# Token embedding of a vision tower: unrolled steps, one statistics instruction a tile, two buffers of rows, the sigmoid factor on its own semaphore

### What does this kernel compute?

```python
x_flat = transpose(x.reshape(2, 64, 4096), (0, 2, 1))
base_out = einsum('blc,ec->ble', silu(x_flat), W_base) + b_base
spline = sigmoid(x_flat[..., None] * bases)            # three bases a channel
h = base_out + einsum('blk,ek->ble', spline.reshape(2, 4096, 192), W_spline) + b_spline
...
def _layernorm(x, axis=-1, eps=1e-05):
    m = mean(x); v = var(x)
    return (x - m) / sqrt(v + eps)
h = h + attn(_layernorm(h), ...)                       # attn divides by the row norm, times g
h = h + ffn(_layernorm(h), ...)
```

### What was edited?

Per step, VectorE's seven dependent statistics instructions (sum, mean, subtract, square, sum, mean, copy) become eight `bn_stats`, one a tile, that give mean and sum of squared deviations of each tile's even and odd elements; one short addition of the two means; and one subtraction that makes `XC`. The variance of all 64 tiles is made by four short instructions after the last step. The rows `hT` have two buffers, and the copy of step n waits for the transposes of step n - 2 in place of n - 1. The first sigmoid waits for `factor` alone, which is loaded first, behind a warm-up activation of one column. TensorE waits for `wtok` alone, VectorE for the biases and `g`. The loops of TensorE, GpSimd and VectorE are written out.

```diff
...
     W = 1024
     WT = W // P
-    STEPS = SEQ // W
+    HALF = W // 2
+    STEPS = BATCH * SEQ // W
     with ExitStack() as ctx:
         m = Scope(nc, ctx, "tok")
-        x2 = m.sb("x2", [P, BATCH, SEQ])
+        x2 = m.sb("x2", [P, BATCH * SEQ])
         wtok = m.sb("wtok", [P, 2, C])
         factor = m.sb("factor", [P, 2])
+        warm = m.sb("warm", [P, 1])
         biases = m.sb("biases", [P, 2, C])
         bias = m.sb("bias", [P, C])
         g = m.sb("g", [P, 1])
         feat = m.sb("feat", [P, 2, 2, W])
-        square = m.sb("square", [P, WT, C])
-        sums = m.sb("sums", [P, WT])
-        mean = m.sb("mean", [P, WT])
+        moments = m.sb("moments", [P, TILES, 6])
+        means = m.sb("means", [P, TILES])
+        apart = m.sb("apart", [P, TILES])
+        spread = m.sb("spread", [P, TILES])
         var = m.sb("var", [P, TILES])
         shifted = m.sb("shifted", [P, TILES])
         root = m.sb("root", [P, 2, TILES])
         inv = m.sb("inv", [P, TILES])
...
-        hT = m.sb("hT", [C, 2, W // 2])
+        hT = m.sb("hT", [C, 2, 2, HALF])
         pH = m.ps("pH", [P, 2, 512])
-        pC = m.ps("pC", [C, 2, 512])
-
+        pC = m.ps("pC", [C, 2, HALF])
+
+        factor_in = m.sem("factor_in")
         weights_in = m.sem("weights_in")
-        x_in = [m.sem(f"x_in{n}") for n in range(BATCH * STEPS)]
+        biases_in = m.sem("biases_in")
+        x_in = [m.sem(f"x_in{n}") for n in range(STEPS)]
         sigmoids_made = m.sem("sigmoids_made")
         silu_made = m.sem("silu_made")
         hT_ready = m.sem("hT_ready")
         hT_made = m.sem("hT_made")
         h_ready = m.sem("h_ready")
-        h_free = m.sem("h_free")
+        h_made = m.sem("h_made")
+        moments_made = m.sem("moments_made")
+        means_made = m.sem("means_made")
         var_made = m.sem("var_made")
         roots_made = m.sem("roots_made")
         dve_chain = m.sem("dve_chain")
-
-        pe_gate, dve_gate = m.sem("pe_gate"), m.sem("dve_gate")
         block = ctx.enter_context(nc.Block())
...
         @block.sync
         def _(sp):
-            for n in range(BATCH * STEPS):
-                b, own = n // STEPS, slice(n % STEPS * W, (n % STEPS + 1) * W)
+            for n in range(STEPS):
+                b, first = divmod(n * W, SEQ)
                 for half in (0, C):
-                    sp.dma_start(x2[half:half + C, b, own], d["x"][b, :, own]).then_inc(x_in[n], 16)
+                    sp.dma_start(x2[half:half + C, own(n)], d["x"][b, :, first:first + W]).then_inc(x_in[n], 16)
             next_weights.load(sp)
 
         @block.scalar
         def _(act):
+            act.dma_start(factor[:], d["tok_factor"]).then_inc(factor_in, 16)
             act.dma_start(wtok[:], d["wtok"]).then_inc(weights_in, 16)
-            act.dma_start(factor[:], d["tok_factor"]).then_inc(weights_in, 16)
-            act.dma_start(biases[:, 0, :], d["b_base"].partition_broadcast(P)).then_inc(weights_in, 16)
-            act.dma_start(biases[:, 1, :], d["b_spline"].partition_broadcast(P)).then_inc(weights_in, 16)
-            act.dma_start(g[:], d["g"].partition_broadcast(P)).then_inc(weights_in, 16)
-            act.wait_ge(weights_in, 80)
+            act.dma_start(biases[:, 0, :], d["b_base"].partition_broadcast(P)).then_inc(biases_in, 16)
+            act.dma_start(biases[:, 1, :], d["b_spline"].partition_broadcast(P)).then_inc(biases_in, 16)
+            act.dma_start(g[:], d["g"].partition_broadcast(P)).then_inc(biases_in, 16)
+            act.wait_ge(factor_in, 16)
+            act.activation(warm[:], factor[:, 0:1], ACT.Sigmoid)
 
             def take_rows(n):
                 for half in range(2):
                     act.wait_ge(hT_ready, 2 * n + half + 1)
-                    if n:
-                        act.wait_ge(h_ready, n)
-                    act.activation(hT[:, half, :], pC[:, half, :], ACT.Copy).then_inc(hT_made, 1)
-
-            act.sem_inc(hT_made, 2)
-            for n in range(BATCH * STEPS):
-                b, own = n // STEPS, slice(n % STEPS * W, (n % STEPS + 1) * W)
+                    if n >= 2:
+                        act.wait_ge(h_ready, n - 1)
+                    act.activation(hT[:, n % 2, half, :], pC[:, half, :], ACT.Copy).then_inc(hT_made, 1)
+
+            for n in range(STEPS):
                 act.wait_ge(x_in[n], 32)
                 if n >= 2:
                     act.wait_ge(hT_ready, 2 * (n - 1))
                 for f in range(2):
-                    act.activation(feat[:, n % 2, f, :], x2[:, b, own], ACT.Sigmoid,
+                    act.activation(feat[:, n % 2, f, :], x2[:, own(n)], ACT.Sigmoid,
                                    scale=factor[:, f:f + 1]).then_inc(sigmoids_made, 1)
                 if n:
                     take_rows(n - 1)
-            take_rows(BATCH * STEPS - 1)
+            take_rows(STEPS - 1)
             act.wait_ge(var_made, 1)
             act.activation(root[:, 0, :], shifted[:], ACT.Sqrt).then_inc(roots_made, 1)
             act.activation(root[:, 1, :], var[:], ACT.Sqrt).then_inc(roots_made, 1)
@@ -245,85 +251,67 @@
         @block.tensor
         def _(pe):
             def embed(n):
-                pe.wait_ge(silu_made, n.of(1) + 1)
-                pe.wait_ge(sigmoids_made, n.of(2) + 2)
+                pe.wait_ge(silu_made, n + 1)
+                pe.wait_ge(sigmoids_made, 2 * n + 2)
                 for half in range(2):
-                    pe.wait_ge(hT_made, n.of(2) + (half + 1))
+                    if n:
+                        pe.wait_ge(hT_made, 2 * (n - 1) + half + 1)
                     for f in range(2):
-                        last = pe.matmul(pC[:, half, :], wtok[:, f, :],
-                                         feat[:, n.odd, f, half * (W // 2):(half + 1) * (W // 2)],
+                        last = pe.matmul(pC[:, half, :], wtok[:, f, :], feat[:, n % 2, f, half * HALF:(half + 1) * HALF],
                                          start=f == 0, stop=f == 1)
                     last.then_inc(hT_ready, 1)
 
             def turn(n):
-                pe.wait_ge(hT_made, n.of(2) + 4)
-                pe.wait_ge(h_free, n.of(1) + 1)
-                pe.sem_inc(pe_gate, 1)
+                pe.wait_ge(hT_made, 2 * n + 2)
+                if n >= 2:
+                    pe.wait_ge(h_made, n - 1)
                 for t in range(WT):
-                    half, col = divmod(t * P, W // 2)
-                    last = pe.transpose(pH[:, n.odd, t * C:(t + 1) * C], hT[:, half, col:col + P], ident[0:C, 0:C])
+                    half, col = divmod(t * P, HALF)
+                    last = pe.transpose(pH[:, n % 2, t * C:(t + 1) * C], hT[:, n % 2, half, col:col + P], ident[0:C, 0:C])
                 last.then_inc(h_ready, 1)
 
-            pe.wait_ge(weights_in, 80)
-            embed(At(0))
-            with pe.Fori(0, BATCH * STEPS // 2 - 1) as i:
-                for n in (At(1, i), At(2, i)):
-                    embed(n)
-                    turn(n.plus(-1))
-            last_step = At(BATCH * STEPS - 1)
-            embed(last_step)
-            turn(last_step.plus(-1))
-            turn(last_step)
+            pe.wait_ge(weights_in, 16)
+            embed(0)
+            for n in range(1, STEPS):
+                embed(n)
+                turn(n - 1)
+            turn(STEPS - 1)
 
         @block.gpsimd
         def _(pool):
-
-            for b in range(BATCH):
-                with pool.Fori(0, STEPS // 2) as i:
-                    for j in range(2):
-                        pool.wait_ge(sigmoids_made, 4 * i + (2 * STEPS * b + 2 * j + 1))
-                        pool.tensor_tensor(feat[0:C, j, 0, :], feat[0:C, j, 0, :],
-                                           x2[0:C, b, bass.ds(i * (2 * W) + j * W, W)],
-                                           ALU.mult).then_inc(silu_made, 1)
+            for n in range(STEPS):
+                pool.wait_ge(sigmoids_made, 2 * n + 1)
+                pool.tensor_tensor(feat[0:C, n % 2, 0, :], feat[0:C, n % 2, 0, :], x2[0:C, own(n)],
+                                   ALU.mult).then_inc(silu_made, 1)
 
         @block.vector
         def _(dve):
             chain = Chain(dve, dve_chain)
-            dve.sem_inc(h_free, 2)
-            dve.wait_ge(weights_in, 80)
+            dve.wait_ge(biases_in, 48)
             chain.then(dve.tensor_tensor(bias[:], biases[:, 0, :], biases[:, 1, :], ALU.add))
             chain.ready()
-            STATS = 7
-
-            def chained():
-                chain.ready()
-                dve.sem_inc(dve_gate, 1)
-
-            with dve.Fori(0, BATCH * STEPS // 2) as i:
-                for j in range(2):
-                    chain.enter(i * (2 * STATS) + (j * STATS + 1))
-                    dve.wait_ge(h_ready, 2 * i + (j + 1))
-                    tiles = bass.ds(i * (2 * WT) + j * WT, WT)
-                    dve.tensor_tensor(H[:, tiles, :], pH[:, j, :].rearrange("p (t c) -> p t c", c=C),
```

(52 more changed lines are left out.)

### What does the profiler show before the change?

The page is one execution under the profiler, slowest core; times in us unless marked ns, Lnnn a source line. Parts: engine busy times, 40 slices in busy tenths (PEclk is TensorE's granted clock), DMA queues, the critical chain, the costliest instruction groups (busy, mean ns, idle before and its releaser), DMA issues. The chain is left out here.

```text
span 2298.4 us, 34531 instructions
## 1 busy us (share of the span) xinstructions
PE 2051.2 (89%) x10692; PEld 1188.0 (52%) x10692; DVE 1566.7 (68%) x1968; ACT 1391.8 (61%) x2106; POOL 637.7 (28%) x789
## 2 busy tenths in 40 slices
PE   5479999987999999388999999999999998589998
PEld 2368888875888887233333333232233333456655
DVE  4667777766777776578787788776766652676665
ACT  4357777755777776134656666767777676234443
POOL 3222342244222422513222220000000000057775
PEclk9579999987999999589999999999999999589999
DMA  3000000000000000100000000000000000277774
GB/s 85 0 1 0 0 0 0 0 0 0 0 0 0 0 0 0 34 22 11 15 8 15 18 8 9 1 8 8 1 8 8 8 15 1 68 166 180 175 168 102
DMA packets 40652, 65.59 MB, mean 29 GB/s; under 512 B 17091, under 2 KB 28003, under 8 KB 40547
## 3 DMA queue, kind: packets, MB, share of 16 engines
q1 hardware_dynamic: 39827, 64.09, 11.9%
q10 hardware_dynamic: 720, 0.13, 0.0%
HBM read 52.10 MB, written 2.36 MB: 24 GB/s over the span
## 5 line engine op out<-in xcount | busy, mean ns | idle before, releaser
L1424 DVE TENSOR_REDUCE ca.peaks<-ca.pM 128x2 f32<-128x1024 f32 (+3 forms) x576 | 627.7, 1132 | 253.9 <-PE ca.pM L1152 136.0
L1320 ACT ACTIVATE ca.probs<-ca.pS 128x512 f32<-128x512 f32 (+3 forms) x1152 | 591.5, 559 | 273.5 <-PE ca.pS L1171 200.9
L1171 PE MATMUL ca.pS<-ca.QT,ca.KT 99*128 99x512 bf16 (+3 forms) x1152 | 422.2, 372 | 34.9 <-ACT ca.probs L1320 30.8
L1152 PE MATMUL ca.pM<-ca.KT,ca.QT 96*128 96x512 bf16 (+3 forms) x1152 | 382.8, 373 | 30.1 <-DVE ca.peaks L1424 23.2
L572 ACT ACTIVATE ga.attn<-ga.pS 128x1024 f32<-128x1024 f32 x256 | 263.6, 1030 | 156.1 <-PE ga.pS L497 139.2
L721 DVE TENSOR_TENSOR ga.attn_lo<-ga.attn,ga.attn_hi 128x1024 fp32r<-128x1024 f32 x256 | 314.0, 1226 | 35.5
L717 DVE CAST ga.attn_hi<-ga.attn 128x1024 fp32r<-128x1024 f32 x256 | 179.0, 699 | 165.5 <-ACT ga.attn L574 165.5
L1191 PE MATMUL ca.pO<-ca.probs,ca.VA 128*32 128x512 f32 (+3 forms) x2304 | 290.7, 577 | 0.0
L574 ACT ACTIVATE ga.attn<-ga.attn 128x1024 f32<-128x1024 f32 x256 | 271.6, 1061 | 30.1
L1171 PEld LDWEIGHTS ca.pS<-ca.QT,ca.KT 99*128 99x128 bf16 x1152 | 110.6, 98 | 344.0 <-ACT ca.probs L1320 308.4
L1373 POOL TENSOR_TENSOR ca.squares<-all.XC 128x256 f32<-128x256 f32 x16 | 9.8, 613 | 768.7 <-DVE all.XC L1462 768.7
(11 more groups left out here) (254 smaller groups left out, 2836.9 us busy)
## 6 DMA issues: line engine op xcount, KB each, us to landing
ex.wb<-wd SPq DMA_DIRECT2D x48, 320.0 KB, 8.9
ex.wb<-wd SPq DMA_DIRECT2D x24, 512.0 KB, 9.0
ex.wb<-wd SPq DMA_DIRECT2D x16, 448.0 KB
ex.wb<-wd SPq DMA_DIRECT2D x40, 128.0 KB
tok.x<-x SPq DMA_DIRECT2D x16, 256.0 KB, 8.4
ca.QT<-ca.QP SPq DMA_DIRECT2D x32, 96.0 KB, 2.3
ca.QT<-ca.QP SPq DMA_DIRECT2D x32, 64.0 KB, 2.1
out<-all.H SPq DMA_DIRECT2D x8, 256.0 KB, 2.8
```

The source lines that it names most:

```text
L1152: last = pe.matmul(pM[:, h, 0:keys], QT[0:STACK, n % 3, h, t * P:(t + 1) * P], KT[0:STACK, b, h // 2, c * CH:c * CH + keys], start=True, s ...
L1171: last = pe.matmul(pS[:, h % 2, q0:CH], KT[:, b, h // 2, (c * CT + t) * P:(c * CT + t + 1) * P], QT[:, n % 3, h, q0:CH], start=True, stop= ...
L1320: act.activation(probs[:, e % 2, hh, q0:CH], pS[:, hh % 2, q0:CH], ACT.Exp, scale=float(HD) ** -0.5).then_inc(probs_made, 1)
L1424: dve.tensor_reduce(peaks[:, t, 2 * k:2 * k + 2, c:c + 1].rearrange("p h c -> p (h c)"), pM[:, 2 * k:2 * k + 2, 0:keys], AX.X, ALU.max).th ...
```

### What were the times without the change?

| | before |
|---|---|
| median of three runs | 2306.8 us (2304.59 to 2307.51) |
| profiled execution: its own time, span | 2300.17 us, 2298.4 us |
| PE, PEld busy | 2051.2 us (89%), 1188.0 us (52%) |
| DVE, ACT, POOL busy | 1566.7 us (68%), 1391.8 us (61%), 637.7 us (28%) |
| mean granted TensorE clock | 0.938 |

### Faster or slower?

New time over old: 0.990, so faster.

The changed kernel takes 2281.4 us (median of four, 2277.3 to 2285.9) against 2305.7 us for the kernel before (2301.6 to 2307.5): ratio 0.990, 95% interval 0.987 to 0.9925. That is 24.3 us faster, where 20 were forecast; the time lies inside the range. The profiled execution of after took 2284.88 us (span 2282.8), 15.6 us less in span than the one of before (2298.4). A fourth run of before moved its median from 2306.8 to 2305.7. The 24.3 and the 15.6 us differ because the profiled execution of before lay 5.5 us under its median and that of after 3.5 us over; the four executions of before spread over 6 us, those of after over 9.

What follows compares the result with a forecast made beforehand. The unoverlapped opening stage bounds the gain: first transposes 22.9, seven periods of 4.4 to 53.7, about 1, 4.6 and 1.3 give 60.6 us against 79.22, 18.6 off; taken as 20 for the clock: 2286.5 us, range 2277 to 2297.

Steps and rivals of the forecast that it cites:

- The start: Opening stage up to the first matmul: early loads take 4 us off, moving it from 17.87 to about 13.9 us.
- The middle: Repeating steps of the opening stage: with two buffers TensorE takes 4.4 us a step, not 5.03; VectorE about 3.9, hidden.
- unless GpSimd's multiplies hold it up: Reservation on VectorE's step of about 3.9 us in the opening stage: GpSimd's multiplies might keep it from falling under TensorE.
- The end: Close of the opening stage: eighth transposes at 53.7 us, last copy, VectorE's last step and variance; tail at 60.6, not 79.22.
- The sum: Opening-stage times added up to the tail at 60.6 us against 79.22: 18.6 us off, TensorE's lower clock not counted.
- one microsecond more for the last copy: End of the opening stage: about 1 us for the last copy, added after the eighth transposes at 53.7 us.
- The price of 0.20 us for one statistics instruction: VectorE's step in the opening stage: each of eight statistics instructions priced like a 64-wide instruction, 0.20 us.
- The clock that the forecast let come back sooner: Stage after the opening one: TensorE's lower clock recovering sooner would make the gain 22 us instead of 18.6; 20 taken.
- The strongest other way: VectorE in the opening stage: 0.69 us per statistics instruction, 7.6 a step, tail about 86, kernel 2313 us; slower given 0.02.

### Why was the prediction right, and where it was not?

**The main cause** of the measured gain is that the embedding stage, which nothing overlaps, hands over 23.7 us earlier: the tail, VectorE's short instructions that make the row scale, starts at 55.48 us in place of 79.22. The median fell by 24.3 us (2305.7 to 2281.4; 21.8 where both were run again). The runs split the lead. TensorE's first transposes came 3.9 us earlier (22.93 against 26.82), and from them to the tail it was 32.55 us in place of 52.40. In that second part a kernel with the early loads, the second buffer and TensorE's and GpSimd's steps written out, but the old looped statistics, took 51.1 us; with VectorE's old statistics written out as well 43.7; with the statistics instructions 32.55. So the statistics instructions gave 11.1 us, writing VectorE's steps out 7.4, and the rest 1.3. Taken back alone from the changed kernel, the second buffer cost 5.1 us there, more than that 1.3, since the longer old step of VectorE hid most of it. The early loads, taken back alone, cost 3.8 us at the first matmul. TensorE's and GpSimd's loops were not put back alone; with one buffer TensorE's period was 5.03 us looped and 5.09 written out, so its loop cost nothing to be seen.

**The start** was forecast 4 us earlier, the first matmul at 13.9 us. It came at 13.60, before a first batch of sixteen matmuls that took 9.41 us in place of 9.03; the first transposes were expected at 22.9 and began at 22.93. The agreement is in part luck, since that batch took 8.72 us when the same kernel was profiled again. What the first sigmoid waited for was now the first rows of x (to 9.93 us), not the factor, which had landed at 5.8. With the loads joined again the first matmul was at 17.13 against 13.33.

**The middle** was forecast at 4.4 us a step, set by TensorE, against 5.03 with one buffer; it was 4.21. With the single buffer the 0.83 us wait for the copy came back and the period was 5.09 us (44.89 to 49.98): the mechanism is shown. VectorE was said to fall under TensorE at about 3.9 us "unless GpSimd's multiplies hold it up". They did: the short addition of the means took 1.58 us in place of 0.17 while a multiply ran, and VectorE followed TensorE at the same 4.21 us. Those steps still fitted the period, and the last two, behind the last multiply, took 2.7 us each, so the multiplies did not delay the end. The Trainium skill, SBUF — State Buffer, section SBUF: two separate sides, says that a VectorE instruction with two SBUF inputs and a GpSimd one that reads SBUF lock the shared ports against each other for a whole instruction. The trace agrees: the addition, with two inputs in SBUF, was held up, and the statistics instructions, with one, ran through the multiply (1.12 us for eight). Two inputs are not the only case: in the kernel before, a mean over eight columns with one input took 2.26 us beside a multiply (at 40.08 us) and 0.17 without.

**The end** is where a term was mis-sized. The sum put the eighth transposes seven full periods behind the first and one microsecond more for the last copy: 54.7 us, and over 0.7 later, at 55.4. But no matmuls stand between the seventh and the eighth transposes; both were over at 49.8 us, 5.6 earlier, of which 0.9 comes from the shorter period. VectorE finished its last two steps in series (from 49.11 and 51.80 us), and the tail came 5.1 us before the 60.6 forecast. The price of 0.20 us for one statistics instruction was close: eight take 1.11 us, 0.14 each. The clock that the forecast let come back sooner, for up to 3.4 us, did not: from the first matmul of the attention to its queries 54.3 us passed at a mean granted clock of 0.56, as against 54.2 at 0.56 before. So the sum's 18.6 us were 5.1 too few at the tail, and the 1.4 us added to it for the clock were not there.

**What followed the stage** neither the sum nor the range named. That 20 us forecast came near 24.3 measured is in part luck: the gain at the tail was larger than the sum, and part of it went again behind the stage.

First, an idle gap of 3.0 us appeared on VectorE at the turn of the attention's outer loop, whose lines did not change, beside packets of the instruction queue. It stood in all six profiled executions with the new statistics and in none of the three with the old. With 20 or 150 one-column memsets ahead of VectorE's code, which only move it, the turn still took 3.1 and 3.4 us. What brings the gap is open.

Second, an order. Before the queries of each batch, GpSimd's addition of the output bias to `H` (4.5 to 5.0 us) and VectorE's last subtraction start within half a microsecond of each other. In the eighteen cases of nine profiled executions, the subtraction went first in the four whose last 128-column matmuls took 0.27 us (2.4 GHz) and second in the fourteen with 0.41 us (1.2 GHz). Where it went second, TensorE waited 8.2 to 8.3 us for it; where first, 5.3 to 5.4. No run set the clock or the order by itself, so that the clock decides the order is inferred from these eighteen cases. The clock also acted directly: in batch 0 the stretch from the attention's first matmul to its queries was 49.0 or 49.1 us at a mean granted clock of 0.64 in two executions, 2.9 of that by the order, and 53.3 to 54.4 us at 0.56 to 0.60 in the other seven.

So a lead at the tail is not carried through whole. With the old statistics put back the stage ended 11.1 us later but the kernel only 1.6 us (2281.8 against 2280.2); with one buffer 6.1 and 0.7. In the profiled executions, up to the attention's last addition to `H`, the gap (3.0), the order (2.9 and 2.8) and the clock (2.0) account for 10.7 of the 11.1 us; with one buffer the order and the clock account for 4.9 of the 6.1. Whether the other executions behind the medians went the same way was not seen, and medians of four to seven executions that spread over 10 to 14 us do not fix a difference of one microsecond.

Third, scatter behind that last addition. From there to the last store it was 1368.6, 1370.1 and 1372.1 us in three executions and 1375.8 to 1378.8 in six; the same changed kernel took 1377.2 in one and 1372.1 in the other. The causal attention, up to its last row maximum, goes with the granted clock of the 300 us that begin some 22 us behind it: 995.4 to 997.4 us in the four executions with a clock of 0.90 or 0.91, 998.8 with 0.89, 1001.7 to 1002.7 in the four with 0.88. From there to the store it was 372.5 to 375.5 us in seven, and 380.0 and 381.1 in two, with 150 memsets and with the joined loads; what cost them 5 us or more was not found. What sets the clock in a given execution, and why the kernel with twenty memsets more took 2273.5 us four times over, stays open.

The strongest other way was a slower kernel, with one statistics instruction at 0.69 us. Eight took 1.11 us together, which refutes it.

### What carries over to other kernels?

Read the stage that nothing overlaps to its last handover, and count the last round by itself: a pipelined period does not apply to the round that has nothing behind it. A loop of dependent short instructions can cost more than their durations show: the same seven instructions and one addition took 5.2 or 5.5 us a step in the loop, with its increments between them, and 4.10 written out; read start to start. Judge a part of a change by the time of the handover it moves as well as by the end time, since an unrelated order of two instructions can take or give 2.9 us of lead each time.

### What was not expected of the hardware?

- The granted clock went with more than the matmuls' length: in all eighteen cases it sorted which of two other engines came first, in fourteen of them by 0.1 us, and that order was worth 2.9 us of TensorE's waiting a time.
- An addition of eight numbers a partition took 1.58 us beside GpSimd's multiply and 0.17 without, and a subtraction of 512 columns 4.92 us beside GpSimd's 4.49 us addition and 0.69 without; eight statistics instructions on 64 columns took 1.12 us beside the multiply and 1.11 without.
- Code that did not change gained 3 us of idle time at a loop's turn, with instruction-queue packets beside it, and moving it by 20 or 150 instructions left 3.1 and 3.4 us from start to start in place of 3.6, where it had been 0.65 before the change.
- Twenty memsets in VectorE's idle time came with 7 us less of the whole (2273.5 against 2280 to 2281), on another chip; 150 did not (2284.4). Why is open.
